# Attention with two score banks and one projection bank; the receptance mix and the state's denominator on other engines in the recurrent steps

## The chip, the cores and the metric

The kernel runs on one core of one Trainium2 chip. The metric is the device time of one execution in microseconds. Before the change it is 944.65 us, the median of three runs (944.46 to 947.78).

## What is computed

Eight sequences of 256 tokens of width 128, in f32, go through two pre-norm blocks, each a mixer and a mixture of experts with a residual:

```
x = x + favor_attention(layernorm(x))        # 16 heads of 64, 128 random features, causal, linear
x = x + moe0(layernorm(x))                   # 32 experts of 64, sigmoid gates, top 4
x = x + rwkv(layernorm(x))                   # 4 layers: time mixing (wkv scan), then channel mixing
x = x + moe1(layernorm(x))                   # 16 experts, top 8, silu(g) * u, and a shared expert
```

Attention of one head: phi(z) = exp(z W - |z|^2 / 2) for q and k; y = (causal(phi(q) phi(k)^T) v) / (its row sums + eps). A time-mixing step mixes h with its shift by one token three ways (xk, xv, xr = h mu + shift(h) (1 - mu)), projects to k, v, r, runs the scans aa and bb over time with a running maximum, and adds sigmoid(r) (e1 aa + e2 v) / (e1 bb + e2) times Wo. Channel mixing adds sigmoid(Wcr xr) Wcv relu(Wck xk)^2.

## The kernel before, in words

Data lies transposed, channels on the 128 partitions, tokens on the free axis, in 4 groups of 512 tokens. Each engine has a program of its own, written out by hand; the engines meet only by semaphores, and each runs its list strictly in order. PSUM has 8 banks of 128 x 512 f32.

**Attention** (`attend_group(g, first, final)` on each engine) takes a group through 8 head pairs p. TensorE's operations for a pair: `proj(g, p, s)` (L399) makes q (s = 0) and k (s = 1) for both heads; `features(p, s, h)` (L415) makes the features of head h; `score(p, i)` (L423, L425) the four causal score tiles, i = 2 x sequence + head; `attend(p, b)` (L436, L437) scores times values and row sums of sequence b; `project_out(g, p)` (L407) Wo. `values` (L389) makes the eight value tiles of the next group. On ScalarE, `squares` (L962, L963) copies and squares the even head from the projection bank, `exps` (L971) makes features, `log_sums` (L980) and `invert_sums` (L986) the reciprocals of the row sums. On VectorE, `copy_odd` and `square_odd` (L1536, L1541) treat the odd head, `mask` (L1547) reads a score bank and writes the masked scores, `excess`, `scale` and `correct` (L1554, L1560, L1568) divide by the sums. Both projections have a bank of their own (`PROJ` 0 and 1), the features have banks 2 and 3, **the scores one, 4**, so `score(i)` waits for mask i - 1; attend has 5 and 6 and everything else 7. Work of the routed experts of the group before (its norm, logits, top 4, gates) is sewn in at p = 0 to 2.

**Experts 0** (`experts0`): per chunk c of 128 hidden rows, `up` (L521), `hidden` on VectorE (L1651), `down` (L533).

**Recurrent steps**: 16 items n (4 layers x 4 groups); a software pipeline over steps s works on item s (first norm, mixes), s - 1 (wkv, output, second norm), s - 2 (channel mixing) and s - 3 (the gate of channel mixing, residual). TensorE: `center1` (L585), `biases` (L591, in nine of the twelve regular steps), `kvr(n, i)` (L616), `variance1` (L601), `ffn_up` (L657), `ffn_gate` (L648), `ffn_down` (L668), `output` (L621), `center2` (L632), `variance2` (L638): 17 products a step. `kvr(n, 2)` is r; it writes bank 5, where the channel mixing of item n - 2 leaves its sum until `gate_ffn` (L1839, VectorE) has read it. VectorE: `norm2` (L1820), `mix2` (L1831), `state_den` is GpSimd's (L1349), as are `state_num` (L1356), `shift2` (L1363) and `add_ffn` (L1369); `mix1(n, i)` (L1729) is VectorE's for all three i, the one of r a step late. `key_below_max`, `step_of_max`, `own_over_past` (L1757, L1750, L1764) are the three tensor_scalar behind `key_minus_past`. ScalarE: `log_var2`, `rstd2`, `sigmoid_gate`, `exp_key`, `exp_past`, `square1`, `exp_own` (L1128, L1132, L1164, L1099, L1089, L1058, L1106), `relu` (L1140).

## Time and profile before

| | |
|---|---|
| median of 3 runs | 944.65 us |
| the profiled execution | 944.19 us |
| its span, first to last instruction | 942.4 us |
| TensorE with matmuls in flight | 912.6 us (97%) |
| VectorE, ScalarE, GpSimd busy | 670.0 (71%), 521.5 (55%), 93.9 us (10%) |
| DMA | 38.15 MB, mean 40 GB/s |
| mean granted TensorE clock | 0.996 |
| attention | from about 20 to 450 us |
| experts 0 | to about 540 us, its last group beside the first recurrent steps |
| recurrent steps | to about 810 us, experts 1 to the end |

A matmul's start is measured, its end is modelled, and matmuls overlap in the pipeline, so busy shares of TensorE say little; distances from start to start say what a matmul costs. In a row, L12 is line 12 of the kernel; `x2` merges two instructions; what stands in brackets is the idle time of the engine before it and what ended it. An f32 product appears as two MATMUL.

### The profile page before, as it was taken

How to read it: one execution, taken by the hardware profiler on the slowest of the kernel's cores; microseconds unless marked ns; L12 is line 12 of the kernel's file. 1: busy time of each engine (PE TensorE's matmuls, PEld its weight loads, DVE VectorE, ACT ScalarE, POOL GpSimd, SP SyncE). 2: the span in 40 equal slices, each digit the busy share in tenths (PEclk: the TensorE clock that was granted, in tenths of full speed). 3: DMA queues.
4: the chain of work that ended last, by engine and by line, in shares of the span. 5: the costliest groups of instructions: out<-in, count | busy, mean ns of one | idle time of the engine just before them, and what ended most of it. 6: DMA issues, size and time to landing. Idle time of an engine off the chain costs nothing.

```text
span 942.4 us, 10472 instructions
## 1 busy us (share of the span) xinstructions
PE 912.6 (97%) x2798; PEld 465.4 (49%) x2798; DVE 670.0 (71%) x1153; ACT 521.5 (55%) x858; POOL 93.9 (10%) x86
## 2 busy tenths in 40 slices
PE   9999999999999999997999999999999999999998
PEld 3566646665566556664444444343443443334443
DVE  3566657667676667766544486899999999756665
ACT  5555455554655455552110143989898989884222
POOL 0000000000000000000000011123332323401000
PEclk9999999999999999999899999999999999999999
DMA  9200000000000002100354520000000000043333
GB/s 353 114 0 1 1 1 3 1 0 1 0 3 0 0 0 59 35 1 1 98 145 140 155 67 23 0 1 0 1 0 1 0 1 0 1 91 69 75 83 91
DMA packets 17502, 38.15 MB, mean 40 GB/s; under 512 B 2416, under 2 KB 2672, under 8 KB 16944
## 3 DMA queue, kind: packets, MB, share of 16 engines
q1 hardware_dynamic: 17456, 37.61, 14.3%
...
## 4 chain that ended last, share of the span: by engine, by line
PE 83%; ACT 7%; issue 4%; DVE 3%; POOL 0%; ACTq 0%; DVEq 0%; POOLq 0%
PE bank L415 11%; PE bank L423 7%; PE bank L436 6%; PE bank L533 6%; PE bank L521 5%; PE bank L668 5%; PE bank L399 4%; PE bank L616 4%; PE bank L794 3%; PE bank L776 3%; PE bank L657 3%; PE bank L425 3%; PE bank L437 3%; PE bank L782 3%; PE bank L407 3%
## 5 line engine op out<-in xcount | busy, mean ns | idle before, releaser
L415 PE MATMUL bank<-stack,wfeat 128*128 128x512 f32 x256 | 133.0, 604 | 3.6 <-ACT stack L963 3.2
L971 ACT ACTIVATE feat<-bank 128x512 f32<-128x512 f32 x128 | 75.9, 593 | 69.6 <-PE bank L415 67.9
L1547 DVE TENSOR_TENSOR scores<-bank,consts 128x384 f32<-128x384 f32 x128 | 71.4, 557 | 46.4 <-PE bank L425 45.7
L980 ACT ACTIVATE hr<-bank,vec 64x512 f32<-64x512 f32 x64 | 43.6, 682 | 97.8 <-PE bank L437 96.9
L423 PE MATMUL bank<-feat 128*128 128x256 f32 x256 | 83.6, 408 | 5.7 <-DVE scores L1547 2.2
L1554 DVE SCALAR_TENSOR_TENSOR hr<-bank,hr 64x512 f32<-64x512 f32 x64 | 44.1, 689 | 57.7 <-ACT hr L986 56.6
L423 PEld LDWEIGHTS bank<-feat 128*128 128x128 f32 x256 | 40.3, 188 | 84.7 <-issue 69.0
L436 PE MATMUL bank<-scores,v_aug 128*128 128x256 f32 x256 | 77.7, 385 | 0.0
L1651 DVE SCALAR_TENSOR_TENSOR hh<-bank,gb 128x512 f32<-128x512 f32 x64 | 44.0, 689 | 46.4 <-PE bank L521 45.4
L657 PE MATMUL bank<-wk,wrwkv 128*128 128x512 f32 x128 | 61.6, 602 | 5.3 <-ACT feat L1140 5.0
L521 PE MATMUL bank<-nrm,wmoe 128*128 128x512 f32 (+1 forms) x128 | 65.9, 601 | 0.0
L533 PE MATMUL bank<-hh,wmoe 128*128 128x512 f32 x128 | 64.7, 595 | 0.6 <-DVE hh L1651 0.6
L668 PE MATMUL bank<-feat,wrwkv 128*128 128x512 f32 x128 | 62.7, 593 | 0.0
L1536 DVE COPY stack<-bank 64x512 f32<-64x512 f32 x64 | 44.5, 695 | 19.0 <-PE bank L399 13.3
L1224 ACT ACTIVATE hr<-bank 128x512 f32<-128x512 f32 (+1 forms) x36 | 21.5, 596 | 61.0 <-PE bank L776 61.0
L425 PEld LDWEIGHTS bank<-feat 128*128 128x128 f32 x256 | 48.6, 190 | 6.6
L437 PEld LDWEIGHTS bank<-scores,v_aug 128*128 128x128 f32 x256 | 48.6, 190 | 6.6
L425 PE MATMUL bank<-feat 128*128 128x128 f32 x256 | 49.2, 274 | 0.0
L437 PE MATMUL bank<-scores,v_aug 128*128 128x128 f32 x256 | 49.2, 274 | 0.0
L415 PEld LDWEIGHTS bank<-stack,wfeat 128*128 128x128 f32 x256 | 39.3, 190 | 15.3 <-issue 8.4
L1541 DVE TENSOR_TENSOR stack<-stack 64x512 f32<-64x512 f32 x64 | 44.0, 688 | 2.1
L1560 DVE SCALAR_TENSOR_TENSOR yt<-bank,hr 64x512 f32<-64x512 f32 x64 | 43.8, 685 | 1.0
...
## 6 DMA issues: line engine op xcount, KB each, us to landing
...
```

What stands on the lines that cost most here:

```text
L415: pe.matmul(bank[FEAT[f % 2]][:, :], wfeat[:, h, :], stack[:, s, h, :], start=True, stop=True).then_inc(S["feat_done"], 1)
L423: pe.matmul(bank[SC][:, 0:T], fk[:, b * T:b * T + P], fq[:, b * T:(b + 1) * T], start=True, stop=True)
L425: pe.matmul(bank[SC][:, T:T + P], fk[:, b * T + P:(b + 1) * T], fq[:, b * T + P:(b + 1) * T], start=True, stop=True).then_inc(S["score_don ...
L436: pe.matmul(o, v0, sc[:, 0:T], start=True, stop=False)
L437: mm = pe.matmul(o[:, P:T], v1, sc[:, T:T + P], start=False, stop=True)
L521: pe.matmul(bank[b][:, :], keys[:, c * P:(c + 1) * P], group(nrm, g), start=True, stop=True).then_inc(S["up_done"], 1)
L533: pe.matmul(bank[b][:, :], vals[:, c, :], hh[:, c % 3, :], start=(c == 0), stop=(c == C0 - 1)).then_inc(S["down_done"], 1)
L657: pe.matmul(bank[6 + j % 2][:, :], wrwkv[:, n // NG, 4 + j, :], xck, start=True, stop=True).then_inc(S["ck_done"], 1)
L668: mm = pe.matmul(bank[RCV][:, :], wrwkv[:, n // NG, 9 + j, :], ckr[:, j, :], start=(j == 0), stop=(j == FC - 1))
L971: act.activation(feat[:, p % 2, i // 2, i % 2, :], bank[FEAT[i % 2]][:, :], ACT.Exp).then_inc(S["feat_exp"], 1)
L1536: dve.tensor_copy(y, bank[PROJ[s]][64:128, :]).then_inc(S["odd_copied"], 1)
L1547: dve.tensor_tensor(scores[:, i, :], bank[SC][:, 0:3 * P], causal, ALU.mult).then_inc(S["masked"], 1)
```

## The change

**Attention.** `PROJ` becomes one bank, 0, and `SC` two, 1 and 4. `score(i)` waits for mask i - 2 instead of i - 1, and scores are issued in twos. The two projections of a pair are issued apart, and each waits until both readers of the one before are done. The values of the next group go to the feature banks instead of the projection banks. ScalarE does `log_sums` and `invert_sums` first in a pair (and a pair later in its list), the squares of the two projections apart. VectorE does the four pieces `excess`, `excess`, `scale`, `scale` in a row behind masks 0 and 1. In the last group two `up` products of experts 0 stand between the last scores, three `hidden` chunks stand before the last pair's normalise, and `project_out` of the last pair, `add_attention`, and the norm, logits and gates of group 4 stand four chunks later in `experts0(1)`, whose `down` sums move from bank 6 to 4.

**Recurrent steps.** For n >= 2, r's mix is made by ScalarE (`scale_r`: dif x mu) and GpSimd (`mix_r`: + shift(h)) instead of VectorE; `state_den` goes from GpSimd to VectorE; r's product goes to bank 4 instead of 5 and waits for `y_done` (`key_minus_past`) of its own item; `gate_ffn` stands before `norm2`; `own_value` right behind `weigh_value`; on ScalarE `sigmoid_gate` before `log_var2`, and `exp_own` before `exp_past`.

The diff, cut to its core:

```diff
+def bank_of_r(n):
+    return 1 if n == 0 else 4 if n < ITEMS - 1 else 5
...
-PROJ, FEAT, SC, AV, OUT = (0, 1), (2, 3), 4, (5, 6), 7
+PROJ, FEAT, SC, AV, OUT = 0, (2, 3), (1, 4), (5, 6), 7
+FIRST_V = (0, 1)
...
     if k < 2:
-        pe.wait_ge(S["stack_odd"], 16 * g)
-        pe.wait_ge(S["stack_even"], 16 * g)
+        pe.wait_ge(S["feat_exp"], 32 * g - 1 + k)
...
-        pe.wait_ge(*evicted(g, 2 * NT - 2 + s, first))
-    else:
-        pe.wait_ge(S["stack_odd"], 16 * g + 2 * (p - 1) + s + 1)
-        pe.wait_ge(S["stack_even"], 16 * g + 2 * (p - 1) + s + 1)
...
+def proj(g, p, s, first=False):
+    if first and p == 0 and s == 0:
+        pe.wait_ge(*evicted(g, 2 * NT - 2, True))
+        pe.wait_ge(*evicted(g, 2 * NT - 1, True))
+    pe.wait_ge(S["odd_copied"], 16 * g + 2 * p + s)
+    pe.wait_ge(S["stack_even"], 16 * g + 2 * p + s)
     w = wq if s == 0 else wk
-    pe.matmul(bank[PROJ[s]][:, :], w[:, p * P:(p + 1) * P], ng[:, :], start=True,
+    pe.matmul(bank[PROJ][:, :], w[:, p * P:(p + 1) * P], ng[:, :], start=True,
...
+        if f < 2 and not first:
+            pe.wait_ge(*evicted(g, 2 * NT - 2 + f, False))
...
-        pe.wait_ge(S["masked"], 32 * g + 4 * p + i)
-        pe.matmul(bank[SC][:, 0:T], fk[:, b * T:b * T + P], fq[:, b * T:(b + 1) * T],
+        pe.wait_ge(S["masked"], 32 * g + 4 * p + i - 1)
+        pe.matmul(bank[SC[i % 2]][:, 0:T], fk[:, b * T:b * T + P], fq[:, b * T:(b + 1) * T],
...
     side, ahead = not first, not final
+    if first:
+        proj(g, 0, 0, True)
     for p in range(NP):
-        c, d = p >= 1, p >= 2
-        if first or p > 0:
-            for s in range(2):
-                proj(g, p, s, first)
-        if c:
-            score(p - 1, 0)
+        if p == 0:
+            proj(g, 0, 1)
+            features(0, 0, 0)
+            if side:
+                project_out(j, NP - 1)
+            features(0, 0, 1)
+            features(0, 1, 0)
+            if side:
+                pe.wait_ge(S["x1_added"], j + 1)
+                center_group(norm_moe0(j), group(x, j), OUT)
+            features(0, 1, 1)
+            proj(g, 1, 0)
+            if side:
+                variance_group(norm_moe0(j), SIDE0[0], OUT)
+            continue
+        score(p - 1, 0)
+        score(p - 1, 1)
         features(p, 0, 0)
-        if side and p == 0:
-            project_out(j, NP - 1)
+        proj(g, p, 1)
+        features(p, 0, 1)
+        score(p - 1, 2)
+        score(p - 1, 3)
+        if side and p == 1:
+            logits(j, E0, OUT)
         if side and p == 2:
             turn_gates(j, E0, OUT)
-        if c:
-            score(p - 1, 1)
-        features(p, 0, 1)
-        if side and p == 0:
-            pe.wait_ge(S["x1_added"], j + 1)
-            center_group(norm_moe0(j), group(x, j), OUT)
-        if side and p == 1:
-            logits(j, E0, OUT)
-        if c:
-            score(p - 1, 2)
         features(p, 1, 0)
-        if c:
-            score(p - 1, 3)
-            attend(p - 1, 0)
-            attend(p - 1, 1)
+        attend(p - 1, 0)
         features(p, 1, 1)
-        if d:
+        if p < NP - 1:
+            proj(g, p + 1, 0)
+        if p >= 2:
             project_out(g, p - 2)
-        if side and p == 0:
-            variance_group(norm_moe0(j), SIDE0[0], OUT)
-    for i in range(4):
-        if ahead:
-            values(g + 1, i)
-        score(NP - 1, i)
+        attend(p - 1, 1)
+    if ahead:
+        values(g + 1, 0)
+    score(NP - 1, 0)
+    score(NP - 1, 1)
+    if ahead:
+        proj(g + 1, 0, 0)
+        values(g + 1, 1)
+    else:
+        pe.wait_ge(S["keys_in"], 16)
+        pe.wait_ge(S["feat_exp"], 32 * NG + 32)
+        up(1, 0, FEAT[0])
+    score(NP - 1, 2)
+    if ahead:
+        values(g + 1, 2)
+    else:
+        up(1, 1, FEAT[1])
+    score(NP - 1, 3)
+    if ahead:
+        values(g + 1, 3)
     attend(NP - 1, 0)
     attend(NP - 1, 1)
+    if ahead:
+        values(g + 1, 4)
+        values(g + 1, 5)
     project_out(g, NP - 2)
     if ahead:
-        for k in range(NT, 2 * NT):
-            values(g + 1, k)
-        for s in range(2):
-            proj(g + 1, 0, s, False)
+        values(g + 1, 6)
+        values(g + 1, 7)
...
+            if c == 5:
                 pe.wait_ge(S["x1_added"], NG + 1)
                 center_group(norm_moe0(NG), group(x, NG), SIDE)
-            if c == 3:
+            if c == 7:
                 variance_group(norm_moe0(NG), SIDE0[0], SIDE)
-            if c == 6:
+            if c == 10:
                 logits(NG, E0, SIDE)
-            if c == 12:
+            if c == 15:
...
+    if i == 2:
+        pe.wait_ge(S["mixed_r"], n + 1)
+    else:
...
-        pe.wait_ge(S["y_done"], 2)
+    if 1 <= n < ITEMS - 1 and i == 2:
+        pe.wait_ge(S["y_done"], n + 1)
     if n >= 1:
         pe.wait_ge(S[("y_done", "x_mid", "r_bounded")[i]], n)
-    if n >= 2 and i != 1:
-        pe.wait_ge(S[("cr_bounded", "", "kv_gated")[i]], n - 1)
+    if n >= 2 and i == 0:
+        pe.wait_ge(S["cr_bounded"], n - 1)
+    if n == ITEMS - 1 and i == 2:
+        pe.wait_ge(S["kv_gated"], n - 1)
...
-        pe.wait_ge(S["r_bounded"], 2)
+    pe.wait_ge(S["r_bounded"], min(n + 2, ITEMS - 1))
...
     pe.wait_ge(S["ck_squared"], 2 * n + j // 2 + 1)
     if j == 0:
-        pe.wait_ge(S["r_bounded"], min(n + 2, ITEMS))
         if n == 0:
             pe.wait_ge(S["x2_added"], NG + 1)
-        if n == ITEMS - 1:
+        else:
             pe.wait_ge(S["kv_gated"], n)
+        if n >= ITEMS - 2:
+            pe.wait_ge(S["r_bounded"], ITEMS)
...
+    if not side:
+        squares(g, 0, 0)
     for p in range(NP):
-        squares(p, 0)
-        squares(p, 1)
+        if p >= 2:
+            log_sums(p - 2)
+            invert_sums(p - 2)
         exps(p, 0)
+        squares(g, p, 1)
         exps(p, 1)
+        exps(p, 2)
         if side and p == 0:
             square_group(norm_moe0(j), SIDE0, OUT)
-        exps(p, 2)
+        exps(p, 3)
         if side and p == 1:
             gate_exp(j, E0)
-        if p >= 1:
-            log_sums(p - 1)
-            invert_sums(p - 1)
-        exps(p, 3)
+        if p < NP - 1:
+            squares(g, p + 1, 0)
         if side and p == 0:
             rstd_group(norm_moe0(j), SIDE0, OUT)
+    log_sums(NP - 2)
...
+def scale_r(n):
+    act.wait_ge(S["diff1"], n + 1)
+    act.wait_ge(S["r_done"], n)
+    act.activation(xr, dif1, ACT.Identity, scale=vec[:, n // NG, MR:MR + 1]).then_inc(S["scaled_r"], 1)
...
@@ -1182,13 +1224,13 @@
 for s in range(1, ITEMS):
     do(log_gate, s - 3)
+    do(sigmoid_gate, s - 3)
     do(log_var2, s - 2)
     do(rstd2, s - 2)
-    do(sigmoid_gate, s - 3)
     do(exp_key, s - 1)
+    do(exp_own, s - 1)
     do(exp_past, s - 1)
     do(square1, s)
...
+    if s >= 2:
+        scale_r(s)
...
+def mix_r(n):
+    pool.wait_ge(S["scaled_r"], n - 1)
+    pool.tensor_tensor(seqs(xr), seqs(xr), h1[:, :, 0:T], ALU.add).then_inc(S["mixed_r"], 1)
...
     if s >= 3:
         pool.wait_ge(S["x_mid"], s)
     do(add_ffn, s - 3)
+    if s >= 2:
+        mix_r(s)
...
+    def normalise(p):
+        excess(p, 0)
+        excess(p, 1)
+        scale(p, 0)
+        scale(p, 1)
...
+    if first:
+        copy_odd(g, 0, 0)
+        square_odd(g, 0, 0)
+    for p in range(NP):
+        if p == 0:
+            copy_odd(g, 0, 1)
+            if side:
+                add_attention(j)
+            square_odd(g, 0, 1)
+            copy_odd(g, 1, 0)
+            square_odd(g, 1, 0)
+            continue
+        mask(p - 1, 0)
+        mask(p - 1, 1)
+        if side and p == 1:
+            norm_group(norm_moe0(j), SIDE0, group(nrm, j))
+        if p >= 2:
+            normalise(p - 2)
+        copy_odd(g, p, 1)
+        square_odd(g, p, 1)
+        if p >= 2:
+            correct(p - 2)
+        if side and p == 2:
+            copy_gates(j, E0, OUT)
+        mask(p - 1, 2)
+        if side and p == 1:
+            copy_logits(j, E0, K0, OUT)
+        mask(p - 1, 3)
+        if side and p == 1:
+            choose(j, E0, K0)
+        if p < NP - 1:
+            copy_odd(g, p + 1, 0)
+            square_odd(g, p + 1, 0)
+        if side and p == 1:
+            weigh(j, E0)
+    if ahead:
+        values(g + 1, 0)
+    mask(NP - 1, 0)
+    excess(NP - 2, 0)
+    mask(NP - 1, 1)
+    excess(NP - 2, 1)
+    scale(NP - 2, 0)
+    scale(NP - 2, 1)
+    correct(NP - 2)
+    mask(NP - 1, 2)
+    mask(NP - 1, 3)
+    if ahead:
+        copy_odd(g + 1, 0, 0)
+        values(g + 1, 2)
+        values(g + 1, 4)
+        values(g + 1, 5)
+    else:
+        for c in range(3):
+            hidden(1, c, FEAT[c % 2])
+    normalise(NP - 1)
+    correct(NP - 1)
+    if ahead:
+        square_odd(g + 1, 0, 0)
...
     if n == 0:
         pad(h1, l, LNB, "pad1_set")
+    else:
+        dve.wait_ge(S["mixed_r"], n)
...
-    if s > 2:
-        do(mix1, s - 1, 2)
     if s > 2 and (s - 1) % NG == NG - 1:
-        dve.wait_ge(S["mixed1"], 3 * s)
+        dve.wait_ge(S["mixed1"], 2 * s)
+        dve.wait_ge(S["mixed_r"], s)
         pad(h1, s // NG, LNB, "pad1_set")
     if s == 2:
         last_hidden(11)
+    do(gate_ffn, s - 3)
     do(norm2, s - 2)
-    do(gate_ffn, s - 3)
     do(weigh_value, s - 1)
+    if s > 2:
+        do(own_value, s - 1)
     if bias_set(s):
         take_biases(*bias_set(s), BIAS_SETS[bias_set(s)[1]], 2)
     if s == 2:
...
         last_hidden(14)
-    do(own_value, s - 1)
-    if s == 2:
+        do(own_value, s - 1)
         last_hidden(15)
+    do(state_den, s - 1)
```

Rows of the built order show the change at three places. First TensorE in one head pair of a group, from the two projections of a pair on in the order before, and from the first score on in the new one; `bank<-ng` is a projection, `bank<-stack` features, `bank<-feat` scores.

```order
L399 MATMUL bank0<-ng,wq 128x512
L399 MATMUL bank1<-ng,wk 128x512
L423 MATMUL bank4<-feat 128x256
L425 MATMUL bank4<-feat 128x128
L415 MATMUL bank2<-stack,wfeat 128x512
L423 MATMUL bank4<-feat 128x256
L425 MATMUL bank4<-feat 128x128
L415 MATMUL bank3<-stack,wfeat 128x512
```

```order
L433 MATMUL bank1<-feat 128x256
L435 MATMUL bank1<-feat 128x128
L433 MATMUL bank4<-feat 128x256
L435 MATMUL bank4<-feat 128x128
L425 MATMUL bank2<-stack,wfeat 128x512
L402 MATMUL bank0<-ng,wk 128x512
L425 MATMUL bank3<-stack,wfeat 128x512
```

Before, each score goes to bank 4 and one product stands between two of them. Now two scores go to banks 1 and 4 in a row, and two features with the projection of k stand between the twos.

Then VectorE in a head pair: `scores<-bank` is a mask, `hr<-bank` and `yt<-bank` are the four pieces of the normalise of two pairs back, `yt<-hr,yt` is correct, COPY and `stack<-stack` are copy_odd and square_odd.

```order
L1554 SCALAR_TENSOR_TENSOR hr<-bank5,hr 64x512
L1536 COPY stack<-bank0 64x512
L1554 SCALAR_TENSOR_TENSOR hr<-bank6,hr 64x512
L1547 TENSOR_TENSOR scores<-bank4,consts 128x384
L1541 TENSOR_TENSOR stack<-stack 64x512
L1547 TENSOR_TENSOR scores<-bank4,consts 128x384
L1560 SCALAR_TENSOR_TENSOR yt<-bank5,hr 64x512
L1547 TENSOR_TENSOR scores<-bank4,consts 128x384
L1560 SCALAR_TENSOR_TENSOR yt<-bank6,hr 64x512
L1547 TENSOR_TENSOR scores<-bank4,consts 128x384
```

```order
L1598 TENSOR_TENSOR scores<-bank,consts 128x384 x2
L1605 SCALAR_TENSOR_TENSOR hr<-bank,hr 64x512 x2
L1611 SCALAR_TENSOR_TENSOR yt<-bank,hr 64x512 x2
L1587 COPY stack<-bank 64x512
L1592 TENSOR_TENSOR stack<-stack 64x512
L1619 SCALAR_TENSOR_TENSOR yt<-hr,yt 128x512
L1598 TENSOR_TENSOR scores<-bank,consts 128x384 x2
```

The pieces of normalise stood between masks; now all four stand in a row behind masks 0 and 1, and ahead of the copy and square of k's odd head.

Last ScalarE in a recurrent step, from the gate's logarithm on: `yt<-bank` and `yt<-yt` are log_var2 and rstd2, the second `wmoe<-wmoe` is sigmoid_gate, `v_aug<-wo` exp_key (128x2x256) and exp_own (128x512), `feat<-bank` square1.

```order
L1160 ACTIVATE wmoe<-wmoe 128x512
L1128 ACTIVATE yt<-bank,vec 128x512
L1132 ACTIVATE yt<-yt 128x512
L1164 ACTIVATE wmoe<-wmoe 128x512
L1099 ACTIVATE v_aug<-wo 128x2x256
L1089 ACTIVATE v_aug<-wv,negdec 128x2x256
L1058 ACTIVATE feat<-bank 128x512
L1106 ACTIVATE v_aug<-wo 128x512
```

```order
L1196 ACTIVATE wmoe<-wmoe 128x512
L1200 ACTIVATE wmoe<-wmoe 128x512
L1164 ACTIVATE yt<-bank,vec 128x512
L1168 ACTIVATE yt<-yt 128x512
L1135 ACTIVATE v_aug<-wo 128x2x256
L1142 ACTIVATE v_aug<-wo 128x512
L1125 ACTIVATE v_aug<-wv,negdec 128x2x256
L1094 ACTIVATE feat<-bank 128x512
```

Between rstd2 and square1 stood sigmoid_gate, exp_key and exp_past; now exp_key, exp_own and exp_past.

## Rows read from the trace of the kernel before

**Rows 1.** The page's busy times: us (share) x instructions

```profile
PE 912.6 (97%) x2798; PEld 465.4 (49%) x2798; DVE 670.0 (71%) x1153; ACT 521.5 (55%) x858; POOL 93.9 (10%) x86
```

**Rows 2.** Timeline, TensorE, a head pair in group 2: start, us, engine, instruction, [idle <-releaser]

```profile
197.47 0.67 PE L423 MATMUL bank<-feat 128*128 128x256 f32 x2
198.19 1.02 PE L415 MATMUL bank<-stack,wfeat 128*128 128x512 f32 x2
...
201.46 0.60 PE L436 MATMUL bank<-scores,v_aug 128*128 128x256 f32 x2
...
202.12 0.60 PE L436 MATMUL bank<-scores,v_aug 128*128 128x256 f32 x2
...
204.09 1.02 PE L415 MATMUL bank<-stack,wfeat 128*128 128x512 f32 x2
...
205.81 1.02 PE L399 MATMUL bank<-ng,wq 128*128 128x512 f32 x2
...
209.38 0.67 PE L423 MATMUL bank<-feat 128*128 128x256 f32 x2
```

**Rows 3.** Timeline, ScalarE, behind attend of that pair

```profile
204.37 1.39 ACT L980 ACTIVATE hr<-bank,vec 64x512 f32<-64x512 f32 x2 [2.88 <-PE bank L437]
...
208.09 0.59 ACT L962 ACTIVATE stack<-bank 64x512 f32<-64x512 f32 x1
...
209.36 0.60 ACT L971 ACTIVATE feat<-bank 128x512 f32<-128x512 f32 x1
```

**Rows 4.** Timeline, VectorE, behind attend of that pair

```profile
206.54 0.69 DVE L1554 SCALAR_TENSOR_TENSOR hr<-bank,hr 64x512 f32<-64x512 f32 x1 [2.15 <-ACT hr L986]
...
208.67 0.56 DVE L1547 TENSOR_TENSOR scores<-bank,consts 128x384 f32<-128x384 f32 x1
```

**Rows 5.** Timeline, TensorE, first features of groups 2 and 3

```profile
126.63 1.12 PE L415 MATMUL bank<-stack,wfeat 128*128 128x512 f32 x2 [0.59 <-ACT stack L963]
...
234.29 1.12 PE L415 MATMUL bank<-stack,wfeat 128*128 128x512 f32 x2 [0.58 <-ACT stack L963]
```

**Rows 6.** Timeline, TensorE, end of attention

```profile
433.45 0.70 PE L423 MATMUL bank<-feat 128*128 128x256 f32 x2 [1.00 <-ACT feat L971]
...
435.11 0.67 PE L423 MATMUL bank<-feat 128*128 128x256 f32 x2 [0.74 <-DVE scores L1547]
...
447.74 2.08 PE L407 MATMUL bank<-yt,wo 128*128 128x512 f32 x2 [3.21 <-DVE yt L1568]
```

**Rows 7.** Windows, behind that: busy (x) by engine, PEclk, DMA share, GB/s

```profile
447.70:454.50 6.80, 5.97 (x7) 2.33 (x8) 1.96 (x4) 1.08 (x2) 0.00 (x0) 0.50 0.14 45
```

**Rows 8.** Timeline, TensorE, first projection and first score of group 1

```profile
20.84 1.08 PE L399 MATMUL bank<-ng,wq 128*128 128x512 f32 x2
...
28.65 0.59 PE L423 MATMUL bank<-feat 128*128 128x256 f32 x2
```

**Rows 9.** Timeline, TensorE, recurrent steps

```profile
600.50 1.02 PE L585 MATMUL bank<-rs,consts 128*128 128x512 f32 x2
...
650.07 1.10 PE L616 MATMUL bank<-wk,wrwkv 128*128 128x512 f32 x2 [0.34 <-DVE wmoe L1839]
...
793.29 1.02 PE L585 MATMUL bank<-rs,consts 128*128 128x512 f32 x2
```

**Rows 10.** Timeline, VectorE, a recurrent step

```profile
682.65 0.74 DVE L1831 SCALAR_TENSOR_TENSOR wk<-feat,vec,stack 128x512 f32<-128x512 f32 x1
...
685.10 1.22 DVE L1831 SCALAR_TENSOR_TENSOR wv<-feat,vec,stack 128x512 f32<-128x512 f32 x1
...
694.49 0.49 DVE L1757 TENSOR_SCALAR wo<-v_aug,negdec 128x512 f32<-128x512 f32 x1
...
696.71 0.75 DVE L1820 SCALAR_TENSOR_TENSOR stack<-bank,vec,yt 128x512 f32<-128x512 f32 x1 [0.28 <-ACT yt L1132]
```

**Rows 11.** Timeline, GpSimd, the same step

```profile
684.67 1.09 POOL L1349 TENSOR_TENSOR scores<-v_aug 128x512 f32<-128x512 f32 x1 [2.13 <-issue]
...
692.37 1.26 POOL L1369 TENSOR_TENSOR rs<-wmoe,rs 128x512 f32<-128x512 f32 x1 [3.21 <-DVE rs L1813]
```

170 lines of the change are left out of this document (65 added, 105 removed).

## The prediction

> **What bounds the kernel now.** I read the page first: TensorE has matmuls in flight for 912.6 of 942.4 us [rows 1], so only time in which its stream is held can be won. A busy engine is not a full one, so the stream is then measured from start to start in TensorE's timeline of one head pair of group 2 [rows 2]. A product of 128x512 in f32 is two matmuls and takes 0.86 us from start to start (two products between 204.09 and 205.81); one head of attend, two of 256 and two of 128 columns, takes 0.66 (201.46 to 202.12). A head pair is 7 such products (2 proj, 4 features, 1 project_out) and 8 of the shorter pieces (4 scores, 4 heads of attend): 7 x 0.86 + 8 x 0.66 = 11.25 us of work, by unrounded starts. Its period is 209.38 - 197.47 = 11.91. So each pair loses 0.66 us, though no row shows an idle gap. It sits at the scores: score(1) holds one bank, score(2) may start only after VectorE's mask has read it, and the one product between them is a little too short. A held score takes 0.72 from start to start (197.47 to 198.19), not 0.66, and the product behind it 0.05 more than 0.86: a matmul whose semaphore comes late has its weights loaded late too.
>
> Then the places where groups meet [rows 5], the end of attention [rows 6, 7], its start [rows 8], and a recurrent step [rows 9 to 11].
>
> **Part 1: two score banks, one projection bank, pairs of scores.** What holds the stream goes if each release comes well before the matmul. I walk one pair in the new order, from the start of the first matmul behind attend(p-2,1), t = 0. TensorE by work alone: scores 0 and 1 to 1.31, feature 2.17, proj(p,1) 3.03, feature 3.89, scores 2 and 3 to 5.20, feature 6.06, attend 7.37, feature 8.23, proj(p+1,0) 9.09, project_out 9.95, attend 11.26. Each result is readable some 0.27 after the next start (204.09, then ScalarE at 204.37 [rows 2, 3]).
> - ScalarE: log_sums now stands first. It starts at 0.28, and normalise can start behind invert_sums at 2.45 [rows 3, 4]; exps(0) 2.45 to 3.05, squares(p,1) 3.3 to 4.5 (two of 0.59), exps(1) 5.1, exps(2) 6.9, exps(3) 9.1, squares(p+1,0) 10.6. Features(p,1,0) wants squares at 5.20: 0.7 us to spare.
> - VectorE: masks of 0.56 at 0.93 and 1.58, then four pieces of normalise of 0.69 from 2.45 to 5.25, copy_odd 5.95, square_odd 6.66, correct 7.37, masks 2 and 3 to 8.53, copy_odd and square_odd of the next to 10.8 [rows 4]. Features(p,1,1) wants square_odd at 7.37: 0.7 to spare. Attend 0 wants scale at 6.06 (0.8), project_out correct at 9.09 (1.7), attend 1 mask 3 at 9.95 (1.4), the next score exps(3) at 11.26 (2.1).
> So all of the 0.66 goes: 28 pairs (7 in each group) give 28 x 0.66 = **18.5 us**. What is late next is square_odd, and then squares.
>
> **Part 2: where groups meet.** A group's period is 234.29 - 126.63 = 107.66 [rows 5]; its work is 8 x 11.25, 8 value products, centre and variance (10 x 0.86 = 8.6) and 12 small matmuls of about 0.11 (a sixth of a head of attend; 1.3), 99.9 in all. 7.8 are lost, 4.6 of them in the seven pairs of part 1, 3.2 at the seam. In the new order I find project_out(7) 0.35 late (VectorE does its normalise only after five other evacuations), features(0,1,0) 0.3, variance 0.2, and about 0.5 left of small matmuls with their own weight loads: 1.35. Three seams: 3 x 1.85 = **5.5 us**.
>
> **Part 3: start of group 1, a cost.** Today both projections have a bank: the first starts at 20.84, the first score at 28.65 [rows 8]. With one bank, proj(0,0) waits for both last value evacuations (about 22.0), proj(0,1) for two squares of ScalarE (23.1 to 24.3, so 24.5), features(0,1,0) for an exp and two more squares (28.5), and the first score for the exp behind them (31.4), with one product (0.86) less behind it than today: 31.4 - 28.65 + 0.86 = **3.6 us lost**, once.
>
> **Part 4: end of attention.** Today the last four scores have nothing between them: 1.16 us at 433.45, then three gaps of 0.91, then 3.37 until project_out(7) at 447.74, which waits for the whole normalise of the last pair [rows 6]. In that gap the engine stood still, and its granted clock over the next 6.8 us was 0.50, the 1.2 GHz level; seven matmuls ran there where 3.0 us would do, 3.8 us lost [rows 7]. Together 11.1. The change puts two up products between scores, gives VectorE three hidden chunks first and moves project_out(7) behind six expert products. By the same walk: score 3 is 0.3 late, attend(7,0) 1.45 (scale(6) ends at 5.85), attend(7,1) 0.4, project_out(7) 0.4: 2.55. No hold is near 3 us, so I take the clock as full. **8.5 us won.** Bounds: 6 (a hold that still drops the clock for a part) to 10.
>
> **Part 5: recurrent steps.** The centre products at 600.50 and 793.29 are twelve steps apart, 16.07 us each, though 17 products are 14.6 [rows 9]; nine of these steps have bias matmuls and three none, and they differ by under 0.1. So a loop through the engines sets it: second variance, its rstd on ScalarE, norm2, gate_ffn on VectorE, which alone frees r's bank for kvr(2) (0.34 idle in front of it at 650.07, L1839 the releaser), first variance, log, exp, relu, ffn_up(2), and round. The change frees kvr(2) from gate_ffn. But the first variance also waits for square1, and on ScalarE rstd2, exp_key, exp_own, exp_past and square1 still stand in a row: sigmoid_gate left the row and exp_own entered it. By their starts square1 ends at about the old time, and the variance comes 0.15 earlier; in 9 steps it waits for take_biases too, which own_value now delays to about the old time. So 3 x 0.15 = 0.5 won. VectorE loses mix1(2) (0.75) and a blocked mix2, gains state_den; it waits 0.28 before norm2 today [rows 10], so its relief is off the path. Costs: scale_r(2) stands before square2 in step 2, which delays variance2 by about 0.65, and state_den(1) delays add_experts by about 0.45. **0.6 us lost.** Bounds: 8 won (rival 3), 9 lost (rival 4).
>
> mix_r is GpSimd's, and GpSimd and VectorE do hold each other: mix2 took 1.22 us beside state_den and 0.74 without it; it ended 0.56 after state_den did (684.67 + 1.09) [rows 10, 11]. mix_r follows add_ffn, which ends at 693.63, and would run 1.09 to 694.7, while the three tensor_scalar of VectorE start at 694.49: they would lose 0.25 us if they are held as mix2 was, and nothing if not. 0.25 fits into the wait of 0.28, so the sum is the same by both. The Trainium skill (SBUF — State Buffer, "SBUF: two separate sides") says that a VectorE instruction with two SBUF inputs or in a 2-port mode and a GpSimd one lock each other out for the whole instruction; the mix2 row agrees, and no row shows a tensor_scalar held. By that rule alone this move speaks against the change (rival 4).
>
> **Sum.** 18.5 + 5.5 - 3.6 + 8.5 - 0.6 = 28.3. The profiled execution took 944.19 us (span 942.4 and 1.8 around it): 915.9. The median of the runs is 0.46 above it; I forecast **916**. Its own range is 910 to 923: the seams and the end may each keep some 3 us more, or 2 less. About 0.5% (4.7 us) is what a measurement of this kernel tells from no change.
>
> **Rivals.**
> 1. *The slow weight load stays.* The lost time is not mask's release but the load before any matmul that carries a wait. For it: the 0.1 us of slow load per score is more than the pure wait. Against: the first score of a pair carries waits too and takes 0.66 today. Then some 0.5 of 0.66 per pair stays, 14 us of the gain: 930. Chance 0.17.
> 2. *The single projection bank and VectorE's batch bind: slower.* square_odd(p,1) now stands behind masks and the four normalise pieces, and features(p,1,1) waits for it; proj(p+1,0) cannot start early because its bank is the same. If it comes 0.7 us later than I walk, each further microsecond is paid in each of 28 pairs. From 1.9 us late on (28.3 + 4.7 over 28 pairs, and the 0.7), the kernel is over 0.5% slower; at 2.0 late, 1.3 per pair: 915.9 + 28 x 1.3 = 952. For it: no order of today shows this batch. Against: the walk's own durations. Chance 0.08.
> 3. *The recurrent loop opens.* With kvr(2) free, the 0.5 of ffn_up(2) goes too: 15 steps, 8 us: 908. Against: the relu behind it has log and exp in front as before. Chance 0.08.
> 4. *mix_r holds VectorE for its whole length.* It starts as the three tensor_scalar do and costs 1.09 less 0.36 of slack in 12 steps: 925. Decided by where mix_r starts. Chance 0.05.
> 5. *Nothing moves*: the scores' wait only changes its bank, and the start eats the end. 944. Chance 0.03.
> The walk itself has 0.59.
>
> **Numbers.** Faster by over 0.5%: the forecast and rivals 1, 3, 4, 0.89; same 0.03; slower 0.08. The range takes in 3, 4 and rival 1: 907 to 930.
>
> **What would show it.** Right: TensorE's period of a pair 11.25 with no late feature; masks 0.65 apart and in twos; group period about 101.3; first score near 31.4; no stretch of clock 0.50 behind attention; recurrent period 15.9 to 16.05, kvr(2) no longer released by L1839's successor. Wrong: a pair of 11.6 or more with features waiting for square_odd (rival 2), or scores still 0.72 apart with all semaphores early (rival 1); a recurrent period off 16.0 by over 0.2, with norm2 late behind mix_r (4) or ffn_up(2) on time (3).

## The result, and the profile after

The changed kernel takes 911.89 us (median of 4 runs, 911.64 to 912.31); the kernel before took 944.56 on the same chip (4 runs, 943.78 to 947.78). The ratio is 0.9648, 95% interval 0.9626 to 0.9671: 32.7 us faster, 4 us below the forecast of 916 and inside its range. The profiled execution has a span of 910.1 us, against 942.4. Of all executions told of here one, of the ten of `three_more_ops`, took 3321 us; the ratio leaves it out, and no trace shows why.

The page's busy times of the changed kernel, in the form of [rows 1]:

```profile
PE 888.6 (98%) x2798; PEld 468.7 (52%) x2798; DVE 665.6 (73%) x1155; ACT 535.2 (59%) x872; POOL 92.7 (10%) x84
```

The number of matmuls is the same, 2798. TensorE has 24.0 us less of them "in flight", and some 8 us less idle time: three quarters of what went was time inside its stream, which the page doesn't show as idle. A hold, below, is the time by which a matmul starts later than the one before it needs: the distance from start to start, less the work. The idle time in brackets is shorter than the hold, as the modelled ends of matmuls lie late.

**A head pair.** TensorE's timeline of the changed kernel in group 2, to be held against [rows 2]: start, duration, engine, line, instruction.

```profile
187.73 1.02 PE L425 MATMUL bank<-stack,wfeat 128*128 128x512 f32 x2
188.59 1.02 PE L402 MATMUL bank<-ng,wk 128*128 128x512 f32 x2
...
190.31 0.59 PE L433 MATMUL bank<-feat 128*128 128x256 f32 x2
...
190.96 0.60 PE L433 MATMUL bank<-feat 128*128 128x256 f32 x2
...
195.50 1.02 PE L410 MATMUL bank<-yt,wo 128*128 128x512 f32 x2
196.36 0.59 PE L446 MATMUL bank<-scores,v_aug 128*128 128x256 f32 x2
...
198.98 1.02 PE L425 MATMUL bank<-stack,wfeat 128*128 128x512 f32 x2
```

From one features(p,0,0) to the next it is 198.98 - 187.73 = 11.25 us, the work and nothing else. Scores stand 0.65 apart, and none of them has the 0.67 that showed a late weight load before. From p = 3 on (p = 2 in group 1) every group shows the same 11.25; the pair with logits (p = 1) went from 12.39 to 11.28, the one with gates (p = 2) from 12.43 to 11.69.

**Where groups meet.** The first feature of groups 2 and 3 [rows 5]:

```profile
122.10 1.02 PE L425 MATMUL bank<-stack,wfeat 128*128 128x512 f32 x2
...
222.74 1.02 PE L425 MATMUL bank<-stack,wfeat 128*128 128x512 f32 x2
```

That is 100.64 us, where it was 107.66; the next group takes 100.29, where it took 107.51.

**The start** [rows 8], from the last value product on:

```profile
19.65 0.59 PE L392 MATMUL bank<-wv,ng 128*128 128x512 f32 x1
21.29 1.10 PE L402 MATMUL bank<-ng,wq 128*128 128x512 f32 x2 [1.05 <-ACT v_aug L983]
23.76 1.10 PE L402 MATMUL bank<-ng,wk 128*128 128x512 f32 x2 [1.37 <-ACT stack L993]
...
27.48 1.98 PE L425 MATMUL bank<-stack,wfeat 128*128 128x512 f32 x4 [0.90 <-ACT stack L993]
...
30.16 0.69 PE L433 MATMUL bank<-feat 128*128 128x256 f32 x2
```

**The end of attention** [rows 6, 7]: the last scores, attend(7,0), project_out(7), and the windows over this stretch and the next.

```profile
408.56 0.60 PE L433 MATMUL bank<-feat 128*128 128x256 f32 x2
...
414.47 0.67 PE L446 MATMUL bank<-scores,v_aug 128*128 128x256 f32 x2 [1.23 <-DVE yt L1611]
...
423.79 1.12 PE L410 MATMUL bank<-yt,wo 128*128 128x512 f32 x2
```

```profile
408.50:424.50 16.00, 14.58 (x55) 8.49 (x53) 11.65 (x19) 4.18 (x6) 0.00 (x0) 1.00 0.11 34
424.50:440.00 15.50, 15.50 (x43) 7.54 (x43) 7.49 (x16) 2.71 (x5) 2.04 (x5) 1.00 0.54 135
```

The granted clock is 1.00 throughout; the stretch of 0.50 is gone. The longest hold is the one before attend(7,0), 1.39 us.

**Recurrent steps** [rows 9 to 11]: ScalarE's scale_r(2) and square2, GpSimd's mix_r, VectorE's key_below_max and TensorE's variance2, which waits for square2, at the transition into the regular steps (564 to 566 us); mix_r and key_below_max in a regular step, and the ffn_up(2) that follows it.

```profile
564.73 0.71 ACT L1206 ACTIVATE wk<-feat,vec 128x512 f32<-128x512 f32 x1
565.35 0.58 ACT L1158 ACTIVATE v_aug<-bank 128x512 f32<-128x512 f32 x1
565.52 1.18 POOL L1404 TENSOR_TENSOR wk<-wk,stack 128x512 f32<-128x512 f32 x1 [9.42 <-ACT wk L1206]
...
565.87 1.11 DVE L1812 TENSOR_SCALAR wo<-v_aug,negdec 128x512 f32<-128x512 f32 x1
...
565.98 1.12 PE L667 MATMUL bank<-v_aug,consts 128*128 128x512 f32 x2 [0.45 <-ACT v_aug L1158]
...
677.82 1.18 POOL L1404 TENSOR_TENSOR wk<-wk,stack 128x512 f32<-128x512 f32 x1
...
678.71 0.58 DVE L1812 TENSOR_SCALAR wo<-v_aug,negdec 128x512 f32<-128x512 f32 x1
...
686.27 1.52 PE L685 MATMUL bank<-wk,wrwkv 128*128 128x512 f32 x3 [0.34 <-ACT feat L1176]
```

The first centre products stand at 568.65 and 761.09, twelve steps apart: 192.44 us, where it was 192.79.

**The account**, from starts in both traces (us, + is won):

| part | forecast | measured | from |
|---|---|---|---|
| 1 and 2, pairs and seams | 18.5 + 5.5 | 26.1 | first score to the first of the last four, 433.45 - 1.16 - 28.65 = 403.64 (1.16 is the hold before the last four, booked to part 4), now 378.40; 0.86 more, since one product that stood ahead of the first score now stands after it |
| 3, start | -3.6 | -3.1 | last value product to first score: 8.23, now 10.51, and 0.86 for that product, which is no longer in it |
| 4, end of attention | 8.5 | 9.3 | last four scores to first centre product: 106.37 and 1.16 of hold, now 98.21 |
| 5, recurrent | -0.6 | -0.9 | transition (506.77 to 568.65) 61.88, was 60.68; twelve steps 0.35 shorter |
| not forecast | | +0.8 | the code ahead of the last value product is the same; that product starts at 20.42, now at 19.65, and in the twelve other traces between 19.88 and 21.73: chance, not the change |
| sum | 28.3 | 32.2 | difference of the spans: 32.3 |

### The profile page after: what moved, and what is told of

Read it like the earlier page. It is cut to its first block, busy times and chain, and to the rows that moved or that the text cites. A ratio compares the mean times of both kernels' runs of the same rounds, so it can differ in the third digit from the quotient of the medians.

```text
span 910.1 us, 10498 instructions
## 1 busy us (share of the span) xinstructions
PE 888.6 (98%) x2798; PEld 468.7 (52%) x2798; DVE 665.6 (73%) x1155; ACT 535.2 (59%) x872; POOL 92.7 (10%) x84
## 4 chain that ended last, share of the span: by engine, by line
PE 84%; ACT 5%; DVE 4%; issue 4%; POOL 0%; DVEq 0%; ACTq 0%; POOLq 0%
PE bank L425 12%; PE bank L446 6%; PE bank L433 6%; PE bank L402 6%; PE bank L415 5%; PE bank L555 5%; PE bank L697 5%; PE bank L823 3%; PE bank L805 3%; PE bank L645 3%; PE bank L447 3%; PE bank L435 3%; PE bank L685 3%; PE bank L811 3%; PE bank L410 3%
## 5 line engine op out<-in xcount | busy, mean ns | idle before, releaser
L425 PE MATMUL bank<-stack,wfeat 128*128 128x512 f32 x256 | 130.6, 595 | 0.9 <-ACT stack L993 0.9
L1598 DVE TENSOR_TENSOR scores<-bank,consts 128x384 f32<-128x384 f32 x128 | 68.3, 554 | 34.8 <-PE bank L435 30.7
L433 PE MATMUL bank<-feat 128*128 128x256 f32 x256 | 76.5, 381 | 0.0
L446 PEld LDWEIGHTS bank<-scores,v_aug 128*128 128x128 f32 x256 | 43.4, 191 | 29.9 <-issue 28.1
L425 PEld LDWEIGHTS bank<-stack,wfeat 128*128 128x128 f32 x256 | 41.9, 191 | 22.7 <-issue 19.5
L447 PEld LDWEIGHTS bank<-scores,v_aug 128*128 128x128 f32 x256 | 48.6, 190 | 6.6
L992 ACT ACTIVATE stack<-bank 64x512 f32<-64x512 f32 x64 | 37.8, 590 | 14.9 <-PE bank L402 14.5
```

The source lines that it names most:

```text
L425: pe.matmul(bank[FEAT[f % 2]][:, :], wfeat[:, h, :], stack[:, s, h, :], start=True, stop=True).then_inc(S["feat_done"], 1)
L433: pe.matmul(bank[SC[i % 2]][:, 0:T], fk[:, b * T:b * T + P], fq[:, b * T:(b + 1) * T], start=True, stop=True)
L446: pe.matmul(o, v0, sc[:, 0:T], start=True, stop=False)
L447: mm = pe.matmul(o[:, P:T], v1, sc[:, T:T + P], start=False, stop=True)
L1598: dve.tensor_tensor(scores[:, i, :], bank[SC[i % 2]][:, 0:3 * P], causal, ALU.mult).then_inc(S["masked"], 1)
```

## The experiments

Each kernel ran beside the kernel before on the same chip. That one's median was 943.4 to 944.2 us in the three groups of runs.

### The two halves apart

`attention_only`: the recurrent part goes back to the old code. `recurrent_only`: the reverse.

```diff
-                if i == 2:
-                    pe.wait_ge(S["mixed_r"], n + 1)
-                else:
-                    pe.wait_ge(S["mixed1"], 2 * n + i + 1)
+                pe.wait_ge(S["mixed1"], 3 * n + i + 1)
...
-                do(gate_ffn, s - 3)
                 do(norm2, s - 2)
+                do(gate_ffn, s - 3)
...
-                if s >= 2:
-                    mix_r(s)
```

> Only the attention's part of the change is made (two score banks, one projection bank, the new order, the hidden chunks ahead and the late project_out); the recurrent steps are those of the kernel before. Theory: the two traces show 0.35 us won in the twelve regular recurrent steps and 1.2 us lost at the transition into them, so the recurrent part costs 0.9 us net, and this kernel takes 911.9 - 0.9 = 911.0 us. Rival: the two parts interact (the recurrent part carries or hides several us of the gain): then it lies 3 us or more away from 911, to either side.

> Only the recurrent part of the change is made (r's mix on ScalarE and GpSimd, state_den on VectorE, gating ahead of the second norm, r's bank); attention is that of the kernel before. Theory: 944.6 + 0.9 = 945.4 us: steps without bias products 0.15 shorter, steps with them unchanged, the transition 1.2 longer. Rival a: freeing r's bank is worth several us that the attention part takes away again: 938 or less. Rival b: GpSimd holds VectorE: 950 or more.

`attention_only` took 913.36 us (ratio 0.9669, interval 0.9645 to 0.9693), `recurrent_only` 944.85 (1.0017, 1.0002 to 1.0032). The first is 2.4 us above its forecast of 911.0, the second 0.6 below 945.4, and neither rival came true: the attention part carries all of the gain, and the recurrent part costs about a microsecond. The traces separate them better. From the first score to the end `attention_only` is 0.7 us shorter than the changed kernel (transition 1.2 shorter, twelve steps 0.35 longer, the rest 0.1). Its total is nevertheless higher, for a reason that has nothing to do with the recurrent steps. This is its start:

```profile
22.44 1.10 PE L399 MATMUL bank<-ng,wq 128*128 128x512 f32 x2 [1.05 <-ACT v_aug L975]
24.91 2.05 PE L399 MATMUL bank<-ng,wk 128*128 128x512 f32 x2 [1.37 <-ACT stack L985]
26.75 2.55 PE L422 MATMUL bank<-stack,wfeat 128*128 128x512 f32 x4
```

```profile
24.80:28.30 3.50, 3.39 (x5) 1.54 (x6) 1.52 (x3) 0.00 (x0) 0.00 (x0) 0.53 0.93 383
```

The two idle times are to the hundredth those of the changed kernel (1.05 and 1.37), yet here TensorE then ran at a granted clock of 0.53, the 1.2 GHz level, for 3.5 us, and the first score came 12.08 us behind the last value product instead of 10.51. So part 3 has a second price, 1.6 us, that is paid in some executions and not in others; it is in five of the eight profiles of experiments that keep this start (`attention_only`, `one_score_bank`, `three_more_ops`, `early_project_out`, `all_mix_vector`), always in this place, and in none of the changed kernel's own four executions. Small differences are therefore read below from the first score on.

### One score bank in the new order

```diff
-            PROJ, FEAT, SC, AV, OUT = 0, (2, 3), (1, 4), (5, 6), 7
+            PROJ, FEAT, SC, AV, OUT = 0, (2, 3), (4, 4), (5, 6), 7
...
-                    pe.wait_ge(S["masked"], 32 * g + 4 * p + i - 1)
+                    pe.wait_ge(S["masked"], 32 * g + 4 * p + i)
```

> The changed kernel with all scores in one bank again (bank 4), each score waiting for the mask before it; the new order, the single projection bank and the rest stay (copy_gates moves behind mask 3 of its pair, as the order would deadlock otherwise). Theory (two adjacent scores need two banks, the new order is only possible with them): score 1 waits for mask 0 and score 3 for mask 2; the kernel before shows 0.91 us of hold between two adjacent scores. 28 pairs x 2 x 0.91 = 51 us, and some 5 in the four last pairs: 968 us. Rival (the gain is the order's, not the bank's): under 920 us.

1072.88 us (ratio 1.1353, 1.1312 to 1.1394): 161 us more than the changed kernel, three times what I expected. A pair takes 17.13 us. Its TensorE rows, VectorE rows and clock:

```profile
208.06 0.59 PE L433 MATMUL bank<-feat 128*128 128x256 f32 x2
...
211.86 0.99 PE L433 MATMUL bank<-feat 128*128 128x256 f32 x2 [2.98 <-DVE scores L1598]
...
213.07 1.91 PE L425 MATMUL bank<-stack,wfeat 128*128 128x512 f32 x2
```

```profile
208.99 0.69 DVE L1587 COPY stack<-bank 64x512 f32<-64x512 f32 x1
209.71 0.69 DVE L1592 TENSOR_TENSOR stack<-stack 64x512 f32<-64x512 f32 x1
210.43 0.69 DVE L1619 SCALAR_TENSOR_TENSOR yt<-hr,yt 128x512 f32<-128x512 f32 x1
211.15 0.56 DVE L1598 TENSOR_TENSOR scores<-bank,consts 128x384 f32<-128x384 f32 x1
```

```profile
212.00:214.90 2.90, 2.90 (x7) 1.67 (x8) 0.56 (x1) 0.00 (x0) 0.00 (x0) 0.51 0.00 0
```

Score 1 waits 0.90, as expected. Score 3 waits 3.14 (211.86 - 208.06 less 0.66), because mask 2 stands on VectorE behind copy_odd, square_odd and correct; and after a stand of 3 us the clock falls to 0.51, which makes up the rest (1.8 us) of the 5.88 that a pair loses. My expectation had priced the wait for a mask at the one place where VectorE is free, and left out what stands in front of it at the other. What follows: the second bank does more than hide one mask. It lets VectorE finish its batch of other operations while two scores lie in their banks.

### VectorE's margin

`one_more_op` and `three_more_ops` add a product whose result nobody reads:

```diff
+                    for e in range(more):
+                        dve.tensor_tensor(rs[0:64, e * G:(e + 1) * G], y, y, ALU.mult)
                     dve.tensor_tensor(stack[0:64, s, 1, :], y, y, ALU.mult).then_inc(S["stack_odd"], 1)
```

> The changed kernel with one more VectorE operation of 64x512 (0.69 us, its result is not used) ahead of square_odd(p,1) in each of 28 pairs. Theory: square_odd(p,1) has 0.7 us to spare before features(p,1,1) wants it, so the cost is under 0.05 us each: 912 to 913.5 us. Rival 2 of the prediction (VectorE's batch binds, no margin): 28 x 0.69 = 19 us, 931 us.

> As with one more operation, but three of them ahead of square_odd(p,1). In the trace with one, the operation took 0.61 us from start to start and a pair 11.25 to 11.30 us, so that the margin is used up. Theory (a chain: everything beyond the margin is paid in every pair): 3 x 0.61 = 1.83 us later, less 0.65 of margin, and 0.07 for a late weight load: 28 x 1.25 = 35 us, 947 us, slower than the kernel before. Rival (VectorE is busy for 8.4 of 11.25 us of a pair and takes the rest up elsewhere): under 925 us.

With one, 913.49 us (0.9678, 0.9654 to 0.9703); pairs take 11.25 us in groups 1 and 4 and 11.30 in 2 and 3, and attention is 1.0 us longer. With three, 941.42 us (0.9970, 0.9953 to 0.9987); pairs take 12.36 and 12.51 us, and attention is 29.0 us longer. The chain in a pair with three, on VectorE (copy_odd, the added operations, the square) and then on TensorE (the feature that waits for it):

```profile
193.22 0.69 DVE L1587 COPY stack<-bank 64x512 f32<-64x512 f32 x1
193.94 1.90 DVE L1593 TENSOR_TENSOR rs<-stack 64x512 f32<-64x512 f32 x3
195.75 0.69 DVE L1594 TENSOR_TENSOR stack<-stack 64x512 f32<-64x512 f32 x1
```

```profile
196.57 1.12 PE L425 MATMUL bank<-stack,wfeat 128*128 128x512 f32 x2 [1.00 <-DVE stack L1594]
```

195.75 - 193.94 = 1.81 us later costs 1.11 to 1.25 us a pair, of which 0.1 is the late weight load: a margin of 0.66 to 0.8, against the 0.7 of my walk. VectorE is busy for 10.1 of the 12.5 us of such a pair; the time left over did not help, since it lies elsewhere. I expected 35 us and saw 29, since I took the dearer price for all 28 pairs: 24 pay, half of them 1.11 us. Pair 1 of each group, where no normalise stands ahead of the square, takes 10.49 or 11.28 us with the three operations and without.

### Scores in twos, or apart

```diff
                     score(p - 1, 0)
-                    score(p - 1, 1)
                     features(p, 0, 0)
+                    score(p - 1, 1)
```

> The changed kernel with features(p,0,0) between scores 0 and 1 of a pair again, as in the kernel before; two score banks stay. Theory (the second bank takes the hold away, and scores in twos only let VectorE begin normalise 0.55 us earlier, which is not yet needed): the margin of square_odd(p,1) falls from 0.65 to about 0.1 us, a pair stays at 11.25 to 11.35 us, 912 to 914.5 us. Rival (scores must stand in twos for the gain): a pair of 11.9 us, 28 x 0.66 = 18 us lost, 930.

914.68 us (0.9680, 0.9659 to 0.9701), just above what was expected; the profiled execution, at clock 1.00, took 912.92 (span 911.1). A pair stays at 11.25 us, and attention is 0.9 us longer, all of it outside the regular pairs. So with the second bank no hold comes back when features(p,0,0) stands between the first two scores.

### The end of attention

```diff
-                        if c == 4:
+                        if c == 2:
                             project_out(NG, NP - 1)
```

> The changed kernel with project_out(7) of the last group only two chunks earlier, behind the first down product instead of behind the third; nothing else moves. TensorE then stands from 420.15 to 423.79 us of the changed kernel's trace, 3.6 us, where it now runs four products and waits 0.21. Theory of the prediction (a hold of about 3 us also brings the clock down, as in the kernel before): 3.4 + 3.8 = 7.2 us lost, 919 us, a stretch of clock 0.50 behind project_out(7). Rival a (only the hold counts): 3.4 us, 915.3. Rival b (later work closes the hole): 912.

916.79 us (0.9704, 0.9673 to 0.9734). From the last scores to the first centre product it is 103.33 us instead of 98.21: 5.1 us lost, 3.4 for the longer hold and 1.7 for the clock. TensorE's rows and the window behind the hold:

```profile
421.33 1.02 PE L555 MATMUL bank<-hh,wmoe 128*128 128x512 f32 x2
425.83 1.30 PE L410 MATMUL bank<-yt,wo 128*128 128x512 f32 x2 [3.48 <-DVE yt L1619]
426.93 1.92 PE L415 MATMUL bank<-nrm,wmoe 128*128 128x512 f32 x2
428.63 1.74 PE L555 MATMUL bank<-hh,wmoe 128*128 128x512 f32 x2
```

```profile
426.30:430.30 4.00, 4.00 (x7) 1.63 (x6) 0.69 (x1) 0.00 (x0) 0.00 (x0) 0.57 0.00 0
```

It lies between my theory (7.2) and the rival (3.4). The clock does fall, but comes back within 4 us, over unbroken products; in [rows 7] it stayed down for 6.8 us, over a second wait (1.0 us, of the centre product for add_attention, at 450.60). The 3.8 us that I had booked to the clock there were clock and second wait together. Both are gone in the changed kernel, so part 4's size was right for a cause that was partly another.

### The start

```diff
-                pe.matmul(bank[PROJ][:, :], w[:, p * P:(p + 1) * P], ng[:, :], start=True,
+                pe.matmul(bank[FIRST_V[s] if first else PROJ][:, :], w[:, p * P:(p + 1) * P], ng[:, :], start=True,
...
                     squares(g, 0, 0)
+                    squares(g, 0, 1)
```

> The changed kernel with the first group's k-projection of pair 0 in bank 1, which no score uses yet, so that it doesn't wait for ScalarE's squares of the q-projection; ScalarE takes squares(0,1) ahead of the first exp. Theory (part 3's loss is the single projection bank's): walked with the durations of the changed kernel's trace the first score comes 2.0 us earlier behind the last value product: 909.9 us. Rival (ScalarE's queue of squares and exps is the limit, not the bank): under 0.5 us.

910.28 us (0.9636, 0.9607 to 0.9665). The first score comes 8.60 us behind the last value product, 1.9 us earlier than in the changed kernel, and everything after it is the same to 0.1 us:

```profile
23.38 1.10 PE L403 MATMUL bank<-ng,wq 128*128 128x512 f32 x2 [1.05 <-ACT v_aug L984]
24.31 1.02 PE L403 MATMUL bank<-ng,wk 128*128 128x512 f32 x2
25.75 3.88 PE L426 MATMUL bank<-stack,wfeat 128*128 128x512 f32 x8 [0.42 <-ACT stack L995]
```

The second projection follows the first without a wait. The single bank, with the place that it gives squares(0,1) behind the first exp, was the cause of 1.9 of part 3's 3.1 us; the edit changes both and doesn't part them. The other 1.2 is the wait for the value evacuations: the first projection now starts 1.64 us behind the last value product, where it was 0.42.

### The recurrent steps

All of r's mixes back on VectorE, everything else as changed:

```diff
                 do(own_over_past, s - 1)
+                if s >= 3:
+                    mix1(s - 1, 2)
...
-                if s >= 2:
-                    mix_r(s)
```

> The changed kernel with every mix of r on VectorE behind own_over_past, as before; scale_r and mix_r are left out of ScalarE's and GpSimd's queues; state_den stays on VectorE. Theory (VectorE's row from norm2 to receive is continuous for 10 us and ends 0.1 us before output wants it): 0.66 us more of which 0.1 (key_below_max held by mix_r) and the wait for rstd2 before norm2 give some back: 0.15 to 0.35 a step in twelve steps, less 0.6 at the transition, where scale_r(2) no longer stands before square2: 1.2 to 3.6 us lost, 914 us. Rival a (VectorE has room): 0.6 us won. Rival b (nothing of it is hidden): 12 x 0.66 = 8 us, 919.

916.01 us (0.9686, 0.9656 to 0.9716), 1.6 us of it the clock at the start. In its trace the twelve steps take 194.78 us, 2.34 more, and the transition 0.6 less: 1.7 lost, inside what I expected. The place is another, though. output is not held; in six steps variance1 is held for 0.16 to 0.45 us by take_biases, as here (0.45 by starts):

```profile
719.12 1.13 PE L625 MATMUL bank<-feat,consts 128*128 128x512 f32 x2 [0.29 <-DVE bias L1753]
```

In the changed kernel the same hold is 0.1 or less. So moving r's mix off VectorE is worth 0.2 us a step, once state_den is there, and costs 0.6 once, at the transition.

relu(0) ahead of exp_r on ScalarE:

```diff
-                do(exp_r, s - 1)
...
                 do(relu, s - 2, 0)
+                do(exp_r, s - 1)
                 do(relu, s - 2, 1)
```

> The changed kernel with relu(0) ahead of exp_r on ScalarE in each recurrent step (log_var1, relu(0), exp_r, relu(1)). ffn_up(2) waits 0.5 us for relu(0) in every step of the changed kernel's trace. Theory (VectorE's row from norm2 to receive is continuous and ends 0.12 us before output wants it, so it takes over the bound): the hold at ffn_up(2) goes and comes back before output; 0.1 us a step, 1 to 2 us won in all, 910.5 us. Rival a (the hold at ffn_up(2) is the bound, rival 3 of the prediction): 0.3 to 0.5 us a step, 4 to 6 us won. Rival b: exp_r and rstd1 come late to VectorE, 1 to 3 us lost.

912.37 us (0.9658, 0.9639 to 0.9677), twelve steps of 192.50 us against 192.44, and a transition 0.3 longer: nothing won. ScalarE's rows say why:

```profile
685.64 0.69 ACT L1176 ACTIVATE feat<-bank,bias 128x512 f32<-128x512 f32 x1 [0.17 <-PE bank L685]
686.23 0.71 ACT L1116 ACTIVATE v_aug<-v_aug,vec 128x512 f32<-128x512 f32 x1
686.84 0.68 ACT L1176 ACTIVATE feat<-bank,bias 128x512 f32<-128x512 f32 x1
```

relu(0) now starts as soon as its product is there, and ffn_up(2) waits 0.17 instead of 0.5; but relu(1) stands behind exp_r, and ffn_up(3) waits 0.33 for it. The hold has moved by one matmul and kept its size. My theory (VectorE's row would take over) was not put to the test by this, since TensorE did not come earlier. Whether VectorE's row would bind is open.

### Repairs together

The first k-projection in its own bank, r's mix of item 2 left on VectorE, take_biases ahead of own_value:

```diff
-                if s >= 2:
+                if s >= 3:
                     mix_r(s)
...
+                if bias_set(s):
+                    take_biases(*bias_set(s), BIAS_SETS[bias_set(s)[1]], 2)
                 if s > 2:
                     do(own_value, s - 1)
-                if bias_set(s):
-                    take_biases(*bias_set(s), BIAS_SETS[bias_set(s)[1]], 2)
```

> Three repairs of the changed kernel together: the first k-projection in its own bank (1.9 us by its trace), r's mix of item 2 left on VectorE (0.6 us at the transition, as the kernel with all mixes on VectorE showed), take_biases ahead of own_value (it ends 0.02 to 0.09 us before variance1 starts; 0.3 us at most). Theory: they add up to 2.7 us, 909.2 us, a transition of 61.3 us from the third centre product's predecessor on, as compared with 61.9. Rival: the transition is held elsewhere and only the start is won, 910.

> The three repairs and relu(0) ahead of exp_r. Theory: as the sum of both kernels of this group, 907.5 to 909 us; by rival a of relu(0) ahead of exp_r 904.

`combined` took 910.10 us (0.9631, 0.9612 to 0.9651; 909.30 to 910.22), `combined_relu` 910.02 (0.9632, 0.9613 to 0.9651). In the trace of `combined` the start is 1.9 us shorter, the transition 61.27 instead of 61.88, and twelve steps 192.45: the first two repairs are there. With take_biases moved, the steps of the first two sets of biases are 0.09 and 0.08 us shorter and those of the third 0.1 longer, as is the first of the twelve: nothing in the sum. From the last value product to the end 2.5 of the 2.7 us are there; the span is only 1.7 shorter, since that product starts 0.8 later than in the changed kernel's trace. The median, at the rival's 910, is 1.8 us below the changed kernel's, but the intervals of the two overlap, and they overlap with `first_k_own_bank`'s (910.28). `combined_relu` missed its 907.5 to 909: relu(0) ahead of exp_r gives nothing here either.

## Why the prediction was right

**What bounds the kernel** was read rightly. The page showed TensorE 97% busy before and 98% after, and of the 32 us 24 came out of that busy time. What a pair loses was found by starts alone: 11.91 against 11.25 [rows 2].

**Part 1** held to the hundredth where a pair has nothing else in it: 0.66 us. `one_score_bank` shows that the new order needs the second bank, and `split_first_scores` that the first two scores may stand together or apart once it is there. That the bank and not the order took away the 0.66 of the old order is argued: no run has the old order with two banks, or one bank with two products between every two scores. The margin of 0.7 at square_odd was measured at 0.66 to 0.8. Rival 1 is excluded: with semaphores early, no score has the slow load. Rival 2's mechanism is real, each microsecond beyond the margin being paid in each pair, but its condition was not met. `three_more_ops` stands on it: 1.8 us late on VectorE, and the kernel is back at 0.997 of the old time.

**Part 2** was 2.1 us too small. A seam won 2.5 us where I forecast 1.85, and of the 1.35 us that I left over in a group 0.7 (100.64 less 99.9) and 0.4 (100.29) are there. No run takes the seam apart, so which of its holds I overrated is open. The measured 2.1 also holds what the pairs with logits and gates won beyond 0.66.

**Part 3** was right in mechanism and 0.5 us too dear. What it missed is that a stand brings a risk with it: 1.6 us of half clock in some executions.

**Part 4**, 8.5 forecast, 9.3 seen. The walk of the holds was good (attend(7,0) 1.39 late, 1.45 forecast; attend(7,1) 0.3, forecast 0.4; project_out(7) 0.2, forecast 0.4): with the late weight loads 2.2 in all, 2.55 forecast. Before they were 11.3 by starts, not 11.1; that the clock's share of it is in part the second wait, as shown, doesn't change the sum, since both went.

**Part 5**, 0.6 forecast, 0.9 lost, with one step wrong in part. Three of twelve steps have no bias products and take 15.87 us, 0.16 less, as forecast; the other nine stay at 16.03 to 16.13. I gave as the cause that take_biases, delayed by own_value, holds variance1. That is so in six steps only, and for 0.1 to 0.2 us. Here are variance1 and ffn_up(0) in one of them, first in the changed kernel, where the centre product starts at 648.90, then in `combined`, where take_biases is early and it starts at 647.23:

```profile
651.09 1.13 PE L625 MATMUL bank<-feat,consts 128*128 128x512 f32 x2
652.05 1.88 PE L685 MATMUL bank<-wk,wrwkv 128*128 128x512 f32 x4
```

```profile
649.39 1.02 PE L626 MATMUL bank<-feat,consts 128*128 128x512 f32 x2
650.25 1.91 PE L686 MATMUL bank<-wk,wrwkv 128*128 128x512 f32 x4
```

With take_biases late, ffn_up(0) starts 3.15 us behind centre (3.21 in the steps of the first set of biases), with it early 3.02: variance1 starts 0.03 to 0.1 later and has a late weight load (0.96 to the next start instead of 0.86). `combined` shortens five of these six steps by 0.09, so the cause that I gave is real there and is part of it. In the three steps of the third set it is another, which I left out: the bias matmuls take 0.58 us of TensorE's own stream, and variance1 starts at 2.39 in the kernel before, in the changed one and in `combined`. Before, kvr(2) waited for gate_ffn in the other steps until 1.36, and the bias matmuls of the first two sets (0.36) were hidden beside that wait. In a step without bias products variance1 now starts at 2.02, held 0.3 by square1.

The transition cost 1.2 us, 1.1 forecast, and 0.6 of it is scale_r(2) ahead of square2, taken back by leaving that mix on VectorE. What sets the period of the regular steps is still open: ffn_up(2) waits in all of them, and moving relu(0) only moved the hold.

**mix_r and VectorE.** I left open whether a tensor_scalar is held by GpSimd. It is: key_below_max takes 0.47 to 0.49 us alone, 1.11 when it starts 0.35 behind mix_r, and ends 0.28 after it (565.52 + 1.18 = 566.70, 565.87 + 1.11 = 566.98); mix2 ended 0.56 after state_den [rows 10, 11]. In regular steps it starts when mix_r has 0.3 left and loses 0.11. The Trainium skill (SBUF — State Buffer, "SBUF: two separate sides") says that a VectorE instruction with two SBUF inputs or in a 2-port mode and a GpSimd one lock each other out for the whole instruction. The rows agree in that key_below_max never ends before mix_r; it has one SBUF input tile, and no row tells whether it ran in such a mode. So rival 4 was decided, as I wrote, by where mix_r starts: 0.9 us ahead of key_below_max. Rival 3 did not come true: ffn_up(2) waits 0.5 us still.
